# Two operand copies and a drain in the windowed attention of a four-block network: the copies from VectorE to ScalarE

## The chip, the cores and the metric

The kernel runs on one Trainium2 chip, on 8 cores. Each core runs the whole network on one of the 8 sequences; no core talks to another. The metric is the device time in microseconds of the slowest core. The engines are named as in the profile: PE (TensorE matmul), PEld (its weight load), DVE (VectorE), ACT (ScalarE), POOL (GpSimd) and SP (SyncE, which only issues DMAs here).

## The reference

Four blocks, each followed by a LayerNorm over a residual: a gated linear recurrence, a ternary linear layer, a full attention with relative positions, and last (`_L1_ffn_ref`) two transformer layers with windowed attention. The change lies in the windowed attention of these two layers (per core 2048 tokens, 8 heads of 64):

```python
def local_attention(q, k, v):
    b, h, n, d = q.shape
    w = n // WINDOW                       # WINDOW = 512, so 4 windows
    bq = q.reshape(b, h, w, WINDOW, d) * QK_SCALE
    ...
    bk, bv = (look_around(bk), look_around(bv))   # window and the one before it
    sim = jnp.einsum('bhwid,bhwjd->bhwij', bq, bk)
    mask = (i < j) | (i > j + WINDOW) | (j == -1)
    sim = jnp.where(mask, -jnp.finfo(sim.dtype).max, sim)
    attn = jax.nn.softmax(sim, axis=-1)
    out = jnp.einsum('bhwij,bhwjd->bhwid', attn, bv)
    return out.reshape(b, h, n, d)
```

## The kernel before

The program is one hand-ordered list of instructions for each engine, with semaphores. `p.op(engine, ...)` puts an instruction at the end of that engine's queue, `p.wait(engine, sem, value)` a wait, `p.drain(engine)` a drain (the engine goes on when its earlier instructions are through), `p.dma(engine, ...)` a DMA issue. An engine takes its queue strictly in order.

`build_block3` is the last block. For each of its two layers (`L`) it makes q, k and v, rotates q and k, transposes v into the tiles `VEL`, and then runs the windowed attention over 8 heads and 4 windows: `iters`, 32 iterations of (h, w), h outermost. Two sets of operand buffers alternate by b = idx % 2 (`ke_ap`: keys, 128 x 1024, in `wj` or `vex`; `qe_ap`: queries, 128 x 512, in `wj`). Row 64 of the keys is 1 and row 64 of the queries holds the negative row maximum, so that one matmul gives score minus maximum. An iteration, in the order of its code:

- *copies*: keys (L1645 for w = 0: 64x512; L1649 for w of 1 to 3: 64x1024) and queries (L1651: 64x512) from the `hb` tiles into `ke_ap` and `qe_ap`, on DVE, then a memset of row 64 of the queries (L1653, token `cpq`), for which PE waits
- *pass 1*: for four tiles of 128 queries, scores (L1674) and the mask as an added constant (L1679) into `pm` on PE, and the row maximum on DVE (L1683). The negation of the four maxima (L1689) follows on DVE
- *maxima to a row*: SP writes them to DRAM (four DMAs into `sc_amax`; all issues have line L49), POOL waits for these and reads them back as one row into `qe_ap` (one DMA)
- `attn_tail()` of the iteration before: the context matmuls (L1609, PE, behind POOL's select), the reciprocal of the row sum (L1614), a cast (L1616) on DVE, a broadcast matmul (L1618), a copy of the context (L1622, ACT) and the product (L1628, DVE)
- *pass 2*: PE waits for the row and for the product of the tail, opens the accumulation (L1705), and computes transposed scores, 8 key tiles (4 for w = 0), alternating two banks of `pb` (L1717); ACT takes the exponential of each (L1728)
- *select*: POOL zeroes the masked entries, two instructions (L1733, L1737), only the second for w = 0

`last_p2b[b]` is the token of the last pass 2 matmul of the iteration two before, the last reader of the same buffers.

Of the kernel before, what the change touches and what calls it, by code (L numbers as in the profile page):

```python
# [9 lines left out]
AF = mybir.ActivationFunctionType  # L10
# [1232 lines left out]
def build_block3(p, es, B):  # L1243
# [19 lines left out]
    s_tr = p.sem("s_tr")  # L1263
    s_ve = p.sem("s_ve")
    s_se = p.sem("s_se")
# [86 lines left out]
    for L in range(2):  # L1352
# [42 lines left out]
        for j in range(4):  # L1395
            p.op("vector", lambda q, jj=j: q.memset(hsh[4 + jj][:, 0:1], 0.0))
            p.op("vector", lambda q, jj=j: q.tensor_copy(out=hsh[4 + jj][:, 1:T],  # L1397
                                                         in_=xr[4 + jj][:, 0:T - 1]),
# [51 lines left out]
        for (b0, ps) in ((0, pm), (4, pb)):  # L1450
            for nb in range(NB):
                for dt in range(4):
                    p.op("vector", lambda q, d=dt, b=b0, n=nb: q.tensor_tensor(
                        out=bfull[:, 0:512], in0=QKV[b + d][:, n * 512:(n + 1) * 512],
# [40 lines left out]
        for side in range(2):  # L1495
# [4 lines left out]
            for dt in range(4):  # L1500
# [14 lines left out]
                if prev_qp:  # L1515
# [3 lines left out]
                    out=prodscr[:, 0:T], in0=s2, in1=t1, op=OP.mult), s_ge)  # L1519
# [4 lines left out]
                for blk in range(4):  # L1524
                    r0 = 32 * blk
                    rin = r0 + 32 if blk % 2 == 0 else r0 - 32
                    p.op("vector", lambda q, a=r0, b=rin, s2=src, t2=TT2: q.tensor_tensor(
                        out=rotscr[a:a + 32, 0:T], in0=s2[b:b + 32, 0:T],
# [6 lines left out]
                    out=prodscr[:, 0:T], in0=prodscr[:, 0:T], in1=rotscr[:, 0:T], op=OP.add), s_ge)  # L1535
# [4 lines left out]
                    out=s2, in0=prodscr[:, 0:T], in1=pm[0:128, 0:T], op=OP.mult), s_ve)  # L1540
# [6 lines left out]
        for vd in range(4):  # L1547
            for tt in range(NTT):
# [9 lines left out]
                for hh in range(2):  # L1558
                    h = 2 * vd + hh
                    p.op("vector", lambda q, t=tt, b=bank, h2=h, hh2=hh: q.tensor_copy(  # L1560
                        out=VEL[t][:, 65 * h2:65 * h2 + 64],
                        in_=pb[:, b * 512:(b + 1) * 512].bitcast(BF16)[:, 64 * hh2:64 * (hh2 + 1)]),
# [3 lines left out]
        for tt in range(NTT):  # L1566
            for h in range(LH3):
                p.op("vector", lambda q, t=tt, h2=h: q.tensor_copy(
                    out=VEL[t][:, 65 * h2 + 64:65 * h2 + 65], in_=onesbc[:]),
# [3 lines left out]
        def ke_ap(bb, r0, r1, c0, c1):  # L1573
            if bb == 0:
                return wj[0][r0:r1, 2048 + c0:2048 + c1]
            return vex[2][r0:r1, c0:c1]

        def qe_ap(bb, r0, r1, c0, c1):
            return wj[1][r0:r1, 2048 + 512 * bb + c0:2048 + 512 * bb + c1]
# [16 lines left out]
        last_p2b = [0, 0]  # L1596
# [3 lines left out]
        def attn_tail():  # L1600
            pd = st["pend"]
            if pd is None:
                return
            h2, w2, fk = pd
            p.wait("tensor", s_ge, st["sel"])
            for kt in range(fk, 8):
                ktt = 4 * w2 + kt - 4
                p.op("tensor", lambda q, t=ktt, hh=h2, a=kt:
                     q.matmul(pb[0:65, 0:512], VEL[t][:, 65 * hh:65 * hh + 65], asl(a),  # L1609
                              start=False, stop=(a == 7)), s_tr)  # L1610
            st["av"] = p.sems["s_tr"].n
            p.wait("vector", s_tr, st["av"])
            p.drain("vector")
            p.op("vector", lambda q: q.reciprocal(out=ccrow, in_=pb[64:65, 0:512]))  # L1614
            p.drain("vector")
            rb = p.op("vector", lambda q: q.tensor_copy(out=rbrow3, in_=ccrow), s_ve)  # L1616
            p.wait("tensor", s_ve, rb)
            p.op("tensor", lambda q: q.matmul(pb[0:64, 1536:2048], onesbr[0:1, 0:64],  # L1618
                                              rbrow3, start=True, stop=True), s_tr)
            rbc = p.sems["s_tr"].n  # L1620
            p.wait("scalar", s_ve, rb)
            p.op("scalar", lambda q: q.activation(out=ctxs, in_=pb[0:64, 0:512],  # L1622
                                                  func=AF.Copy), s_se)
            ctok = p.sems["s_se"].n
            p.wait("vector", s_tr, rbc)
            p.wait("vector", s_se, ctok)
            p.drain("vector")
            st["ctx"] = p.op("vector", lambda q, hh=h2, a=512 * w2: q.tensor_tensor(  # L1628
                out=xb[4 + hh // 2][64 * (hh % 2):64 * (hh % 2) + 64, a:a + 512],
                in0=ctxs, in1=pb[0:64, 1536:2048], op=OP.mult), s_ve)  # L1630
            st["pend"] = None

        iters = [(h, w) for h in range(LH3) for w in range(NW3)]
        for idx, (h, w) in enumerate(iters):
            b = idx % 2
            hb0 = 64 * (h % 2)
            qtile = QKV[h // 2]
            ktile = QKV[4 + h // 2]
            q0 = w * 512
            if last_p2b[b]:  # L1640
                p.wait("vector", s_tr, last_p2b[b])
            p.drain("vector")
            if w == 0:
                p.op("vector", lambda q, o=ke_ap(b, 0, 64, 512, 1024), kt=ktile, r0=hb0:
                     q.tensor_copy(out=o, in_=kt[r0:r0 + 64, 0:512]))  # L1645
            else:
                p.op("vector", lambda q, o=ke_ap(b, 0, 64, 0, 1024), kt=ktile, r0=hb0,
                     a=(w - 1) * 512:
                     q.tensor_copy(out=o, in_=kt[r0:r0 + 64, a:a + 1024]))  # L1649
            p.op("vector", lambda q, o=qe_ap(b, 0, 64, 0, 512), qt=qtile, r0=hb0, a=q0:  # L1650
                 q.tensor_copy(out=o, in_=qt[r0:r0 + 64, a:a + 512]))  # L1651
            cpq = p.op("vector", lambda q, o=qe_ap(b, 64, 65, 0, 512):
                       q.memset(o, 0.0), s_ve)  # L1653
            p.wait("vector", smb[b], smb[b].n)
            redtok = {}
            p.wait("tensor", s_ve, cpq)
            for qt in range(4):
                base = (qt % 2) * 1024
                if qt >= 2:
                    p.wait("tensor", s_ve, redtok[qt - 2])  # L1660
                lq = qe_ap(b, 0, 128, qt * 128, (qt + 1) * 128)
                if w >= 1:
                    segs = [(0, 128, cnL), (128, 384, None), (512, 128, cnR)]
                    rlo = 0
                else:
                    segs = ([(512 - qt * 128, qt * 128, None)] if qt > 0 else []) + \
                           [(512, 128, cnR)]
                    rlo = 512 - qt * 128
                for si, (r0, nlen, cn) in enumerate(segs):
                    last = (si == len(segs) - 1) and cn is None  # L1670
                    p.op("tensor", lambda q, o=pm[:, base + r0:base + r0 + nlen], l=lq,
                         r=ke_ap(b, 0, 128, qt * 128 + r0, qt * 128 + r0 + nlen),
                         sp=(cn is None):
                         q.matmul(o, l, r, start=True, stop=sp),  # L1674
                         s_tr if last else None)
                    if cn is not None:
                        p.op("tensor", lambda q, o=pm[:, base + r0:base + r0 + nlen],
                             c2=cn, idb=identb:
                             q.matmul(o, idb[:], c2[:], start=False, stop=True),  # L1679
                             s_tr if si == len(segs) - 1 else None)  # L1680
                p1tok = p.sems["s_tr"].n
                p.wait("vector", s_tr, p1tok)
                p.op("vector", lambda q, bs=base, r=rlo, qt2=qt, bb=b: q.tensor_reduce(  # L1683
                    out=mcs[bb][:, qt2:qt2 + 1].rearrange("p (a o) -> p a o", a=1),
                    in_=pm[:, bs + r:bs + 640].rearrange("p (a j) -> p a j", a=1),
                    axis=AX.X, op=OP.max), s_ve)
                redtok[qt] = p.sems["s_ve"].n
# [689 lines left out]
```

How the kernel before makes its waits and increments, by code:

```python
    def dma(self, eng, out, in_, sem):  # L47
        sem.n += 16
        self.on(eng, lambda q, o=out, i=in_, s=sem: q.dma_start(out=o, in_=i).then_inc(s.h, 16))
# [1 line left out]
    def wait(self, eng, sem, val=None):  # L51
        v = sem.n if val is None else val
        if v > 0:
            self.on(eng, lambda q, s=sem, vv=v: q.wait_ge(s.h, vv))
# [1 line left out]
    def op(self, eng, fn, sem=None, k=1):  # L56
        if sem is not None:
            sem.n += k
            self.on(eng, lambda q, f=fn, s=sem, kk=k: f(q).then_inc(s.h, kk))
            return sem.n
        self.on(eng, lambda q, f=fn: f(q))
        return None
```

## Time and profile before

| | us |
|---|---|
| median of 2 runs, slowest core | 10493.71 |
| lowest, highest of them | 10375.96, 10611.47 |
| the profiled execution, slowest core | 10416.0 |
| its span (core 7) | 10414.5 |

The profiled execution is the one that the rows come from. It is nearer to the lower of the two runs. By stage of the span on core 7: the first two blocks take about 1200 us, the full attention about 5070, and the last block the rest. Its two windowed attentions lie at about 6774 to 7580 and 8725 to 9530 us. In the rows, "busy" is the time in which an engine works on instructions, and the idle time before an instruction stands with what ended it ("<-releaser"). `x2` means two neighbouring instructions merged in one row.

### The profile page before, as it was taken

How to read it: one execution, taken by the hardware profiler on the slowest of the kernel's cores; microseconds unless marked ns; L12 is line 12 of the kernel's file. 1: busy time of each engine (PE TensorE's matmuls, PEld its weight loads, DVE VectorE, ACT ScalarE, POOL GpSimd, SP SyncE). 2: the span in 40 equal slices, each digit the busy share in tenths (PEclk: the TensorE clock that was granted, in tenths of full speed). 3: DMA queues.
4: the chain of work that ended last, by engine and by line, in shares of the span. 5: the costliest groups of instructions: out<-in, count | busy, mean ns of one | idle time of the engine just before them, and what ended most of it. 6: DMA issues, size and time to landing. Idle time of an engine off the chain costs nothing.

```text
span 10414.5 us, 59609 instructions; the slowest of 8 cores (10344.3 to 10414.5 us)
## 1 busy us (share of the span) xinstructions
PE 5304.8 (51%) x19111; PEld 2023.3 (19%) x19111; DVE 2706.1 (26%) x3977; ACT 1670.9 (16%) x3009; POOL 839.8 (8%) x813
## 2 busy tenths in 40 slices
PE   4352464555455555555545564233449843444794
PEld 2111121111111111111111121011114311111341
DVE  5756402000000000000000022633341135334314
ACT  2100011222222222222222200011101010111100
POOL 0000000000000000000000000211101102111010
PEclk7675785555555555555555576555568865556896
DMA  3000230111111111111111112000003210000231
GB/s 57 9 4 0 47 42 27 37 35 38 38 38 37 36 33 34 34 32 38 38 38 38 34 48 53 4 0 1 0 9 35 28 18 0 0 0 5 28 33 65
DMA packets 458421, 285.23 MB, mean 27 GB/s; under 512 B 307482, under 2 KB 403995, under 8 KB 454027
## 3 DMA queue, kind: packets, MB, share of 16 engines
q0 software_dynamic: 222240, 81.89, 6.9%
q1 hardware_dynamic: 180588, 120.34, 4.5%
q10 hardware_dynamic: 55296, 79.19, 2.1%
q8 instruction: 168, 2.75, 0.1%
q14 instruction: 129, 1.06, 0.1%
HBM read 227.39 MB, written 118.96 MB: 33 GB/s over the span
## 4 chain that ended last, share of the span: by engine, by line
PE 43%; DVE 17%; DMA 15%; ACT 12%; issue 6%; SPq 3%; DVEq 1%; POOL 1%; ACTq 1%; POOLq 0%; PEld 0%; PEldq 0%
DMA sc_amax<-amaxc 6%; ACT xb L1128 6%; PE pm L1133 6%; DMA sc_qre<-wm 5%; PE pm L1903 3%; PE pb L1924 3%; SPq L49 3%; DVE wm L971 2%; PE pm L1111 2%; PE pm L1425 2%; PE pb L1145 2%; PE pb L1969 2%; PE pm L1969 2%; PE pb L1717 2%; PE pm L1121 2%
## 5 line engine op out<-in xcount | busy, mean ns | idle before, releaser
L971 DVE RECIPROCAL wm<-pm 1x512 f32<-1x512 f32 x64 | 214.5, 3352 | 3976.4 <-PE pm L967 3976.4
L1128 ACT ACTIVATE xb<-pm 128x512 bf16<-128x512 f32 x1024 | 611.8, 597 | 1604.3 <-PE pm L1121 921.5
L1133 PE MATMUL pm<-xb,U 128*65 128x512 bf16 x576 | 339.6, 590 | 605.5 <-ACT xb L1128 605.5
L49 POOL DMA_DIRECT2D wj<-sc_qre x128 | 70.5, 553 | 4246.9 <-PE pm L1116 2149.3
L1011 PE MATMUL pb<-wj 128*128 128x512 bf16 x256 | 146.5, 585 | 507.9 <-ACT wm L1017 472.1
L1683 DVE TENSOR_REDUCE amaxc<-pm 128x1 f32<-128x640 f32 (+4 forms) x256 | 182.1, 740 | 729.1 <-PE pm L1679 727.7
L1728 ACT ACTIVATE xb<-pb 128x512 bf16<-128x512 f32 x448 | 243.1, 594 | 601.8 <-PE pb L1717 601.7
L1111 PE MATMUL pm<-qer,wj 128*128 128x512 bf16 (+4 forms) x576 | 307.7, 534 | 0.0
L220 PE MATMUL pm<-xb,wj 128*128 128x512 bf16 x512 | 144.3, 452 | 280.7 <-ACT U L231 258.3
L1121 PE MATMUL pm<-wj 128*128 128x512 bf16 (+4 forms) x576 | 286.9, 498 | 0.0
L1705 PE MATMUL pb<-wm,zbuf 1*65 1x512 bf16 x64 | 38.6, 603 | 483.7 <-DMA wj<-sc_amax 483.7
L1614 DVE RECIPROCAL wm<-pb 1x512 f32<-1x512 f32 x64 | 214.5, 3352 | 225.7 <-PE pb L1609 224.7
L1133 PE MATMUL pm<-xb 128*65 128x512 bf16 x256 | 155.4, 607 | 215.3 <-ACT xb L1128 215.3
L1133 PEld LDWEIGHTS pm<-xb,U 128*65 128x65 bf16 x576 | 74.5, 129 | 943.6 <-issue 943.6
L1171 ACT ACTIVATE xb<-pb 128x384 bf16<-128x384 bf16 (+1 forms) x256 | 101.4, 482 | 959.8 <-PE pb L1160 959.8
L1903 PE MATMUL pm<-xb,wm 128*128 128x512 bf16 (+1 forms) x704 | 192.7, 399 | 99.1 <-DVE xin L1851 99.1
L1017 ACT ACTIVATE wm<-pb 128x512 f32<-128x512 f32 x256 | 152.9, 597 | 548.6 <-DMA sc_qre<-wm 520.3
L1425 PE MATMUL pm<-xb,wm 128*128 128x512 bf16 x384 | 112.7, 421 | 217.8 <-DVE xin L1397 166.8
L1106 PE MATMUL pm<-identf,wj 128*128 128x128 f32 (+1 forms) x256 | 93.6, 396 | 246.3 <-DMA wm<-sc_qre 246.3
L49 POOL DMA_DIRECT2D wm<-l1f_w x152 | 128.1, 850 | 1049.9 <-PE pm L1903 529.4
L1145 PE MATMUL pb<-xb,onesbc 128*1 128x512 bf16 (+4 forms) x576 | 200.3, 521 | 0.0
L1133 PE MATMUL pm<-xb,vex 128*65 128x512 bf16 x192 | 116.6, 607 | 161.6 <-ACT xb L1128 161.6
(435 smaller groups left out, 9478.7 us busy)
## 6 DMA issues: line engine op xcount, KB each, us to landing
sc_qre<-wm ACTq DMA_DIRECT2D x256, 256.0 KB, 2.0
xb<-sc_e SPq DMA_DIRECT2D x256, 128.0 KB, 2.3
wm<-l1f_w POOLq DMA_DIRECT2D x116, 256.0 KB, 4.3
sc_xspill<-xr SPq DMA_DIRECT2D x16, 1024.0 KB, 14.4
wm<-W_qkv POOLq DMA_DIRECT2D x48, 256.0 KB, 4.6
sc_e<-xb ACTq DMA_DIRECT2D x112, 96.0 KB, 2.0
sc_e<-xb SPq DMA_DIRECT2D x112, 96.0 KB, 1.9
xin<-x SPq DMA_DIRECT2D x16, 512.0 KB, 4.0
```

What stands on the lines that cost most here:

```text
L49: self.on(eng, lambda q, o=out, i=in_, s=sem: q.dma_start(out=o, in_=i).then_inc(s.h, 16))
L971: p.op("vector", lambda q, c2=ctxp: q.reciprocal(out=srow[0:1, 0:512], in_=c2[64:65, 0:512]))
L1111: q.matmul(o, l, r, start=s1, stop=s2), s_tr)
L1121: q.matmul(o, l, r, start=s1, stop=s2), s_tr)
L1128: q.activation(out=o, in_=i_, func=AF.Exp), s_se)
L1133: q.matmul(o, l, r, start=st, stop=False), None)
L1145: q.matmul(o, onesbc[:], r, start=False, stop=False), None)
L1425: q.matmul(o, l, r, start=st, stop=sp),
L1728: q.activation(out=o, in_=i_, func=AF.Exp), s_se)
L1903: q.matmul(o, l, r, start=st, stop=sp),
L1924: q.matmul(o, l, r, start=st, stop=sp),
L1969: q.matmul(o, l, r, start=st, stop=sp),
```

## The change

In each iteration the key and query copies move from DVE to ACT, as activations with `func=AF.Copy`. They stand at the same place of the program, ahead of pass 1. ACT now waits for `last_p2b[b]` as well, and PE waits, besides for the memset, for the last ACT copy (`cps`). The drain ahead of the copies and the drain ahead of the reciprocal in `attn_tail` are gone. The memset of row 64 stays on DVE.

```diff
             st["av"] = p.sems["s_tr"].n
             p.wait("vector", s_tr, st["av"])
-            p.drain("vector")
             p.op("vector", lambda q: q.reciprocal(out=ccrow, in_=pb[64:65, 0:512]))
...
             if last_p2b[b]:
+                p.wait("scalar", s_tr, last_p2b[b])
                 p.wait("vector", s_tr, last_p2b[b])
-            p.drain("vector")
             if w == 0:
-                p.op("vector", lambda q, o=ke_ap(b, 0, 64, 512, 1024), kt=ktile, r0=hb0:
-                     q.tensor_copy(out=o, in_=kt[r0:r0 + 64, 0:512]))
+                p.op("scalar", lambda q, o=ke_ap(b, 0, 64, 512, 1024), kt=ktile, r0=hb0:
+                     q.activation(out=o, in_=kt[r0:r0 + 64, 0:512], func=AF.Copy))
             else:
-                p.op("vector", lambda q, o=ke_ap(b, 0, 64, 0, 1024), kt=ktile, r0=hb0,
+                p.op("scalar", lambda q, o=ke_ap(b, 0, 64, 0, 1024), kt=ktile, r0=hb0,
                      a=(w - 1) * 512:
-                     q.tensor_copy(out=o, in_=kt[r0:r0 + 64, a:a + 1024]))
-            p.op("vector", lambda q, o=qe_ap(b, 0, 64, 0, 512), qt=qtile, r0=hb0, a=q0:
-                 q.tensor_copy(out=o, in_=qt[r0:r0 + 64, a:a + 512]))
+                     q.activation(out=o, in_=kt[r0:r0 + 64, a:a + 1024], func=AF.Copy))
+            cps = p.op("scalar", lambda q, o=qe_ap(b, 0, 64, 0, 512), qt=qtile, r0=hb0, a=q0:
+                       q.activation(out=o, in_=qt[r0:r0 + 64, a:a + 512], func=AF.Copy), s_se)
             cpq = p.op("vector", lambda q, o=qe_ap(b, 64, 65, 0, 512):
                        q.memset(o, 0.0), s_ve)
             p.wait("vector", smb[b], smb[b].n)
             redtok = {}
             p.wait("tensor", s_ve, cpq)
+            p.wait("tensor", s_se, cps)
```

## Rows read from the trace of the kernel before

**Rows 1.** The page, part 1: busy time of each engine and share of the span.

```profile
PE 5304.8 (51%) x19111; PEld 2023.3 (19%) x19111; DVE 2706.1 (26%) x3977; ACT 1670.9 (16%) x3009; POOL 839.8 (8%) x813
```

**Rows 2.** Windows: length, busy time of PE, PEld, DVE, ACT, POOL; clock, DMA share.

```profile
6774.00:7580.00 806.00, 318.60 (x1079) 117.20 (x1079) 278.57 (x351) 141.16 (x256) 123.03 (x88) 0.58 0.02 0
...
8725.00:9530.00 805.00, 328.27 (x1100) 120.92 (x1101) 283.00 (x357) 141.76 (x257) 122.89 (x88) 0.58 0.02 0
...
7139.00:7146.00 7.00, 5.51 (x16) 1.74 (x17) 0.00 (x0) 4.34 (x8) 0.00 (x0) 0.50 0.00 0
7146.00:7151.00 5.00, 3.06 (x19) 1.67 (x17) 3.61 (x5) 0.00 (x0) 3.83 (x2) 0.71 0.00 0
```

**Rows 3.** Waits, 6774 to 7580 us: who for whom, total us, times, longest.

```profile
POOL wj L49 <- DMA sc_amax<-amaxc: 444.8, 31, 52.5
...
PE pb L1705 <- DMA wj<-sc_amax: 249.2, 32, 13.2
...
PE pm L1674 <- DVE wj L1653: 14.5, 1, 14.5
```

**Rows 4.** Timeline of one iteration: start us, us, engine, line, operation, tiles, count, idle.

```profile
7131.75 0.42 DVE L1649 COPY vex<-hb 64x1024 bf16<-64x1024 bf16 x1
7132.10 0.28 DVE L1651 COPY wj<-hb 64x512 bf16<-64x512 bf16 x1
7132.52 0.48 DVE L1653 MEMSET wj<- 1x512 bf16 x1
...
7144.88 1.08 ACT L1728 ACTIVATE xb<-pb 128x512 bf16<-128x512 f32 x2 [0.34 <-PE pb L1717]
...
7145.07 0.31 PE L1674 MATMUL pm<-vex,wj 128*128 128x128 bf16 x1
...
7148.30 1.91 POOL L1737 TENSOR_SCALAR_AFFINE_SELECT xb<-xb 128x2048 bf16<-128x2048 bf16 x1
7148.44 0.31 PE L1679 MATMUL pm<-cnR,identb 128*128 128x128 bf16 x1
7149.77 0.47 DVE L1689 TENSOR_SCALAR amaxc<-amaxc 128x4 f32<-128x4 f32 x1
7150.36 0.59 PE L1609 MATMUL pb<-xb,wj 128*65 128x512 bf16 x2 [1.61 <-POOL xb L1737]
...
7157.22 0.68 DVE L1628 TENSOR_TENSOR xb<-wm,pb 64x512 bf16<-64x512 f32 x1 [0.97 <-PE pb L1618]
...
7163.86 0.49 POOL L49 DMA_DIRECT2D wj<-sc_amax  x1 [13.65 <-DMA sc_amax<-amaxc]
7165.79 0.60 PE L1705 MATMUL pb<-wm,zbuf 1*65 1x512 bf16 x1 [8.79 <-DMA wj<-sc_amax]
```

**Rows 5.** ACT: timeline rows, then one line's rows (duration ns min/median/max, starts, forms).

```profile
6405.65 2.06 ACT L1433 ACTIVATE hb<-pm 128x512 bf16<-128x512 f32 x4 [149.56 <-PE pm L1425]
6564.36 1.83 ACT L1464 ACTIVATE pm<-pm 8x2048 f32<-8x2048 f32 x1 [43.57 <-PE pb L1459]
6566.13 1.81 ACT L1465 ACTIVATE pb<-pb 8x2048 f32<-8x2048 f32 x1
...
L1728 ACT ACTIVATE xb<-pb x448: 591/594/598, 6792.7 to 9509.7; 128x512 bf16<-128x512 f32 x150
...
L263 ACT ACTIVATE U<-U,cmisc x8: 2001/2002/2004, 113.4 to 567.6; 128x2048 f32<-128x2048 f32 x8
...
L145 ACT CAST xb<-xr x128: 292/293/298, 34.1 to 80.4; 128x128 bf16<-128x128 f32 x128
```

**Rows 6.** Timeline: negations of other iterations (w 1, 2, 0) and one POOL issue.

```profile
6798.99 0.17 DVE L1689 TENSOR_SCALAR amaxc<-amaxc 128x4 f32<-128x4 f32 x1
...
7121.47 0.83 DVE L1689 TENSOR_SCALAR amaxc<-amaxc 128x4 f32<-128x4 f32 x1
...
7137.06 0.49 POOL L49 DMA_DIRECT2D wj<-sc_amax  x1 [14.79 <-DMA sc_amax<-amaxc]
...
7174.59 0.17 DVE L1689 TENSOR_SCALAR amaxc<-amaxc 128x4 f32<-128x4 f32 x1
```

## The prediction

> **What bounds the kernel now.** I read the page's busy line first: PE is busy 51% of the span, DVE 26%, ACT 16% [rows 1]. No engine is full, so a lighter DVE is worth something only where an engine waits for it. The change touches one stage, the windowed attention of `build_block3`. It runs once per layer, 32 iterations each, so 64 in all, and takes 806 and 805 us of the 10414.5 us span [rows 2]. In it DVE is busy 279 of 806 us.
>
> Next come the waits of that stage in the first layer. The largest is POOL waiting for the DMA of the row maxima to DRAM, 444.8 us in 31 waits, about 14 us each. Then PE waits at L1705 for the DMA that reads them back, 249.2 us, in all 32 iterations. PE waits for the last instruction of the copy group (the memset L1653) once, in the first iteration of the layer [rows 3]. So the loop that sets the time is: pass 1 of iteration i (L1674, L1679), the four maxima and the negation on DVE (L1683, L1689), the DMA out, the DMA back, the opening matmul L1705, pass 2 (L1717) with its exponentials on ACT (L1728), pass 1 of i+1. What lies beside it is free: the context tail (L1614 to L1628), and the copies.
>
> The timeline of one iteration shows where the copies lie. The DVE copies for the pass 1 at 7145.07 stand at 7131.75 and 7132.10, and their memset ends at 7133.00: 12 us early. PE starts that pass 1 right behind its own last pass 2 matmul, which is issued before the last two exponentials have ended: these end at 7144.88 + 1.08 = 7145.96, so pass 1 starts 0.89 us before ACT is free [rows 4]. I compared all 62 transitions between iterations of one layer on this core: the lead is about 0.9 us in every one, 1.2 in one.
>
> **The change, part by part.** *The two drains.* One stands ahead of the reciprocal, one ahead of the copies. Both lie in the tail on DVE. In rows 4 the tail's product ends at 7157.22 + 0.68 = 7157.90, and L1705 starts at 7165.79, released by the DMA: 7.9 us of cover. As L1705 is released by the DMA in all 32 iterations [rows 3], they are worth 0. Without the cover they would be worth the drain alone, under 0.1 us each.
>
> *The two copies leave DVE.* 0.42 and 0.28 us each iteration, hidden as shown: 0. Only in the first iteration of each layer does PE wait behind them; on ACT they can run while DVE still fills V, which gives back about 2 x 0.28, 0.6 us, twice: -1.2 us [rows 3, 4].
>
> *The two copies arrive on ACT.* Here the order of the queue decides. The copies of iteration i+1 are written after the exponentials of i, and ACT takes its instructions in order. So they start when the last exponential is through, and PE, which now waits for them too, can't start pass 1 ahead of that. What was hidden on DVE lands on the loop. The price needs the time of an ACT copy that this kernel never makes (64 x 1024 and 64 x 512, bf16, SBUF to SBUF). Nearest rows [rows 5]: four 128x512 activations in 2.06 us, one of them 0.60, so (2.06 - 0.60) / 3 = 0.487 from start to start, 0.11 less than the duration; 8x2048 starts its successor after 1.77 us, so 512 more elements cost (1.77 - 0.487) / 3 = 0.43. That gives 0.487 + 0.43 = 0.915 to the second copy's start, plus 0.60 for it, minus the 0.11 overlap at the front: 1.40 us from the last exponential's end to the copies' end. From above: SBUF sources take 0.293 at 128 elements and 2.002 at 2048, a line that gives 1.09 and 0.635 at 1024 and 512, with no overlap at all 1.73. With overlap these rows give 1.50. I take 1.45, between the two with overlap, since every queued pair of rows 5 overlaps. From an engine's end to the start of a matmul that waits for it: 7148.30 + 1.91 = 7150.21 to 7150.36, 0.15 [rows 4]. The shift of pass 1 is then 0.89 + 1.45 + 0.15 = 2.5 us; where w is 0 the first copy has 512 elements less, 2.1 us (the two ends: 2.44 and 2.77; 2.0 and 2.3).
>
> *A weighing against the skill.* The rows above show a queued ACT instruction starting before the one ahead has ended. The Trainium skill (VectorE: DVE Perf Modes, "The TRN2 errata") gives ScalarE from SBUF 224 cycles at 1.2 GHz plus one per element. An estimate from that page, with no overlap, is 1.04 and 0.61 us, and the whole sum below would be +150 instead of +139 us. The Trainium skill (Perfetto Trace Analysis, "Optimizing Scalar/DVE Operations") also says that a copy with a DVE performance mode is faster on DVE and that moving it pays if DVE is saturated. By that rule this change has no case, and DVE's share in rows 2 agrees.
>
> *What the shift gives back.* The negation L1689 takes 0.17 us undisturbed, but 0.47 when it meets the affine selects on POOL: it ends at 7149.77 + 0.47 = 7150.24, 0.03 after the select (7150.21) [rows 4, 6]. All transitions into w = 2 and 3 look so. The selects follow the exponentials and aren't moved, so a pass 1 that comes 2.5 us later finds them done: 0.30 us back. (Where PE's clock rose early enough the maxima were done sooner and the negation took 0.83, row 7121.47, so the most is 0.66.) Into w = 1 only one select ran, and into w = 0 the negation already takes 0.17 [rows 6]: nothing back.
>
> *What stands behind the waiting instructions.* On PE the context matmuls L1609 are queued behind pass 1. They start at 7150.36, behind the select, while pass 1's last matmul ended at 7148.75; 2.5 us later it ends at 7151.25, so they come under 1 us later, inside the 7.9 us. The loop's DMA moves 2.2 us, so that cover grows. On ACT the copies hold up only the context copy L1622, 10 us later. SP and POOL get no new work, and `last_p2b` is two iterations old.
>
> *PE's clock.* Pass 2 runs at 1.2 GHz (granted 0.50), and the clock rises in pass 1 (mean 0.71) [rows 2]. Now 2.3 us of idle time stand between the two. The pass 1 shown, with maxima done at 7149.77, begins at the low clock, and I price every later one so: 0 beyond the sum. Where the clock rose early the maxima were done 0.36 us sooner, which is what the negation at 7121.47 waited longer (0.83 against 0.47); a later pass 1 would keep that gain or lose it, and the low end of the sum holds it.
>
> **The sum**, per transition: 16 into w = 1 at 2.5, 32 into w = 2 and 3 at 2.5 - 0.3 = 2.2, 14 into w = 0 at 2.1, and the two first iterations: 40 + 70.4 + 29.4 - 1.2 = +139 us. With the low ends (2.44, 1.78, 2.0) it is 123, with the high ends (2.77, 2.47, 2.3) 154. Against the profiled execution's 10416 us: 10555, 1.3% more. The two runs shown lie at 10376 and 10611, median 10494, so the profiled one is near the lower.
>
> **Rivals.**
>
> *ACT waits for POOL (slower by over 2%).* DVE's negation waits until POOL's select is over [rows 4]. If an ACT copy did the same, the first (started before the select) would run and the second would wait for both selects, until 4.25 us after the last exponential: pass 1 then comes at 4.25 + 0.6 + 0.15 = 5.0, a shift of 5.9. Into w = 1, with one select, 3.8; the sum is 32 x 5.6 + 16 x 3.8 + 14 x 5.9 = - 1.2 = +322 us, 10738. It decides from +208 us on, 3.4 us for each transition. Against it: no row has ACT at work beside a select, so the trace is silent, but ACT shows no spread like the negation's anywhere (0.591 to 0.598 over 448 exponentials, rows 5). The Trainium skill (SBUF — State Buffer, "SBUF: two separate sides") holds that only DVE and GpSimd share a port pair and ACT never waits; no run shown here can test that. Chance 0.07, and 0.03 for other ways past 208 us (a copy twice as long as the rows say).
>
> *The DMA takes it up (not slower).* The DMA out is the largest wait and varies. If its landing were set by something other than its issue, a start 2.2 us later would land at the same time and the sum would be about 0: 10416. It needs a landing 2.2 us sooner after the issue in each iteration. From the negation's end to POOL's next issue it is 13.6 us in one iteration (7150.24 to 7163.86) and 14.8 in the one before it (7122.30 to 7137.06), and these two issues stand no round time apart [rows 4, 6]: the landing follows the issue. Chance 0.06.
>
> *DVE was the bound (faster).* Were the copies and drains on the loop, their removal would give 0.42 + 0.28 + 0.1, some 0.8 us x 62, 50 us: 10366. The single wait for L1653 per layer speaks against it. Chance 0.03, 0.02 of it for more than 2%, should a drain hold up more than its own length.
>
> **How the numbers follow.** The forecast has 0.81 of the chance, its own range is 10490 to 10660: the low end is the lower of the runs shown plus the sum's low end, 10376 + 123, less 9, the high end is their median plus its high end, 10494 + 154, plus 12. The 9 and the 12 stand for scatter in the DMAs (the two above differ by 1.2 us; 1.2 x the root of 62 is 9). That leaves out 0.19, so it is also the range. About 2% is what a measurement of this kernel can tell from no change, and the forecast lies inside: within 2% 0.88 (0.81, 0.06 and 0.01 of the last), slower 0.10, faster 0.02.
>
> **What would show it.** In the changed profile: two ACT rows at L1645/L1649 and L1651 right behind the last L1728, about 0.92 from start to start, 0.6 for the second; PE's L1674 waiting for ACT about 2.3 us in 62 of 64 iterations; no such wait in the first of a layer; L1689 at 0.17 nearly everywhere; POOL's wait for the DMA out about as long from its issue; both stages some 69 us longer and nothing else changed. It is wrong if the second copy starts after a select (rival one), if PE does not wait for ACT at L1674, or if the time from L1689 to POOL's issue shrinks (rival two).

## The result and the profile after

The changed kernel takes 10568.38 us (median of 11 runs, 10498.64 to 10725.45), the kernel before 10409.89 us (median of 10 runs). The ratio is 1.0155, with a 95% interval of 1.012 to 1.019: slower by 1.5%, within the 2%. Runs in which one die was disturbed are left out of this and all later ratios; the last kernel of the series below had two such runs of four, and its ratio comes from the other two, without an interval. The forecast was 10555 us and the ratio 1.013.

In the profiled execution (10571.2 us) core 1 is the slowest. It is not the core that was slowest before, so the table below compares each core with itself. First the waits of core 1 in its first windowed attention (who for whom, total us, times, longest). They answer to [rows 3], which are of core 7:

```profile
POOL wj L49 <- DMA sc_amax<-amaxc: 518.4, 32, 51.8
...
PE pb L1705 <- DMA wj<-sc_amax: 276.7, 31, 12.9
...
PE pm L1674 <- ACT wj L1650: 69.4, 31, 2.6
PE pm L1674 <- DVE wj L1652: 14.0, 1, 14.0
```

The third row is new: PE waits for the query copy on ACT in every iteration but the first of the layer, 2.2 us each. In the second layer it is 69.1 us in 31. POOL's wait in the first row is 525.0 us on core 7, longer than in [rows 3]. That fits a DMA that starts later behind selects that did not move: from the negation to pass 2 that core takes 15.54 us, where it took 15.37.

The timeline of one transition on that core answers to [rows 4, 5, 6]:

```profile
7067.73 1.09 ACT L1728 ACTIVATE xb<-pb 128x512 bf16<-128x512 f32 x2 [0.34 <-PE pb L1717]
7068.72 1.04 ACT L1648 ACTIVATE vex<-hb 64x1024 bf16<-64x1024 bf16 x1
7069.10 1.91 POOL L1733 TENSOR_SCALAR_AFFINE_SELECT xb<-xb 128x2048 bf16<-128x2048 bf16 x1 [8.50 <-ACT xb L1728]
7069.66 0.62 ACT L1650 ACTIVATE wj<-hb 64x512 bf16<-64x512 bf16 x1
7070.42 0.27 PE L1674 MATMUL pm<-vex,wj 128*128 128x128 bf16 x1 [2.30 <-ACT wj L1650]
...
7071.15 1.91 POOL L1737 TENSOR_SCALAR_AFFINE_SELECT xb<-xb 128x2048 bf16<-128x2048 bf16 x1
...
7075.08 0.17 DVE L1689 TENSOR_SCALAR amaxc<-amaxc 128x4 f32<-128x4 f32 x1
```

The exponentials end at 7067.73 + 1.09 = 7068.82. The key copy starts 0.10 us ahead of that, the query copy 0.94 us later and under POOL's select, and it ends at 7070.28. Pass 1 starts at 7070.42, 1.60 us after the exponentials, where it started 0.89 us before them [rows 4]. The negation now takes 0.17 us.

From rows like these I took the means over all 62 transitions of a core. "Loop" is the time from the first negation of a layer to its last, both layers together. "Negation to pass 2" holds the DMA out, the DMA back and L1705.

| | before, core 7 | after, core 7 | before, core 1 | after, core 1 |
|---|---|---|---|---|
| pass 1 against the last exponential's end | -0.90 | +1.53 | -0.90 | +1.53 |
| pass 1 to the negation's end | 4.64 | 4.47 | 4.63 | 4.47 |
| negation's own time | 0.38 | 0.17 | 0.40 | 0.17 |
| loop, both layers | 1524.8 | 1678.3 | 1527.6 | 1662.2 |

Over the six cores whose DMA wait did not change its character (more on that at the end) the loop grew from 1530.1 to 1669.8 us, +139.7. Cores 2 and 3 grew by 74 and 56 us only, because their second layer ran with a shorter DMA wait; over all eight cores the mean is +121. Core 7, the slowest before, grew by 80 us in span against 153.5 in the loops: before, 1176 us passed from the last reciprocal of its first loop to the first of its second, and after 1115, in code that the change does not touch. The rest of core 1's longer span lies in such code too. Windows of its last stretch, before and after (the clock is the third number from the end):

```profile
9430.00:10357.00 927.00, 642.84 (x2611) 267.68 (x2609) 321.93 (x334) 66.52 (x103) 94.47 (x91) 0.82 0.25 37
```

```profile
9565.00:10569.00 1004.00, 721.68 (x2608) 284.10 (x2606) 321.95 (x334) 66.51 (x103) 94.50 (x91) 0.74 0.23 34
```

Same instructions, 77 us longer, at a granted clock of 0.74 instead of 0.82. From the last reciprocal of the second loop to the end core 1 takes 893.6 us before and 971.9 after, core 4 893.7 and 893.9. So this part is the clock of that core in that execution, not the change.

### The profile page after: what moved, and what is told of

Its sections match the earlier page's. It is cut to its first block, busy times and chain, and to the rows that moved or that the text cites. A ratio compares the mean times of both kernels' runs of the same rounds, so it can differ in the third digit from the quotient of the medians.

```text
span 10569.6 us, 59605 instructions; the slowest of 8 cores (10440.3 to 10569.6 us)
## 1 busy us (share of the span) xinstructions
PE 5324.1 (50%) x19111; PEld 2026.0 (19%) x19111; DVE 2656.4 (25%) x3849; ACT 1759.4 (17%) x3137; POOL 839.7 (8%) x813
## 4 chain that ended last, share of the span: by engine, by line
PE 43%; DVE 17%; DMA 15%; ACT 13%; issue 6%; SPq 3%; POOL 1%; DVEq 1%; ACTq 1%; POOLq 0%; PEld 0%; PEldq 0%
DMA sc_amax<-amaxc 6%; ACT xb L1128 6%; PE pm L1133 6%; DMA sc_qre<-wm 5%; PE pm L1903 3%; PE pb L1924 3%; SPq L49 3%; DVE wm L971 2%; PE pm L1111 2%; PE pm L1425 2%; PE pb L1145 2%; PE pb L1969 2%; PE pm L1969 2%; PE pm L1121 2%; ACT wm L1017 1%
## 5 line engine op out<-in xcount | busy, mean ns | idle before, releaser
L1705 PE MATMUL pb<-wm,zbuf 1*65 1x512 bf16 x64 | 38.6, 603 | 561.7 <-DMA wj<-sc_amax 561.7
```

## The experiments

The theory: the whole loss comes from where the copies stand in ACT's queue. The rivals: ACT work as such costs; the drains or DVE's relief matter; ACT is held by POOL's select; the DMA wait absorbs a shift.

### The drains alone

```diff
             p.wait("vector", s_tr, st["av"])
-            p.drain("vector")
...
                 p.wait("vector", s_tr, last_p2b[b])
-            p.drain("vector")
             if w == 0:
```

> The kernel before with the two drains gone and nothing else. Theory (the copies' place in the ACT queue carries the whole loss): 0, within 15 us of the kernel before; pass 1 starts 0.9 us before the last exponential's end as before, and PE's wait for the DMA at L1705 stays about 250 us per layer. Rival (the drains held the loop): faster by up to 0.1 to 0.2 us in each of 62 iterations, some 10 us; or the removed drains let DVE run into POOL's selects and cost time, which would show as L1689 longer than 0.47 us.

The ratio is 1.0019 (0.9978 to 1.006). Pass 1 starts 0.90 us before the last exponential's end, as before. The drains cost nothing that can be measured. The rival's other sign, a longer negation, is there but small: one of 1.85 us on each core, the mean 0.43 us where it was 0.39, and from pass 1 to the negation's end 4.66 us instead of 4.63. On this chip the loop of the drains-only kernel is longer for another reason: from the negation to pass 2 it takes 16.4 to 16.7 us, where the first profile had 15.4 to 15.7. The kernel before is slower on it too, 10494.74 us in the median of 25 runs. So kernels are compared by their ratio or within one chip. The next three ran on the same chip as this one.

### Only the query copy on ACT

```diff
-                p.op("scalar", ... q.activation(out=o, in_=kt[r0:r0 + 64, ...], func=AF.Copy))
+                p.op("vector", ... q.tensor_copy(out=o, in_=kt[r0:r0 + 64, ...]))
```

> Only the query copy (64x512) is on ACT, the key copy is back on DVE; both drains gone. Theory (price by queue: what stands on ACT behind the last exponential): pass 1 starts at -0.11 + 0.62 + 0.15 = +0.66 us after the last exponential's end, in every iteration whatever w, a shift of 1.55 us; the negation falls to 0.17 us (-0.3 in 32 of 62), sum 62 x 1.55 - 9.6 = +86 us, ratio about 1.008. Rival (moving any copy costs a fixed wait between the engines, not the copies' length): the same shift of 2.4 us as in the full change, +139 us. Rival (ACT waits for POOL's select): the copy starts 2 us or more after the last exponential.

Pass 1 starts +0.69 us after the last exponential's end on all cores, against +0.66 expected and +1.53 with both copies. The ratio is 1.0066 (1.0016 to 1.0117), against 1.008. The rival with a fixed price for moving any copy is out. The wait for POOL is not put to the test here, since the one copy starts ahead of the select; the changed kernel's query copy started 0.56 us behind the select's start and ran at once, and so it is out by that profile. The timeline of core 7:

```profile
7105.25 1.09 ACT L1728 ACTIVATE xb<-pb 128x512 bf16<-128x512 f32 x2 [0.34 <-PE pb L1717]
7106.23 0.62 ACT L1650 ACTIVATE wj<-hb 64x512 bf16<-64x512 bf16 x1
7106.99 0.26 PE L1674 MATMUL pm<-vex,wj 128*128 128x128 bf16 x1 [1.35 <-ACT wj L1650]
```

### Two more copies on ACT

```diff
+            for r3 in (0, 64):
+                p.op("scalar", lambda q, r=r3, qt=qtile, r0=hb0, a=q0:
+                     q.activation(out=bfull[r:r + 64, 0:512], in_=qt[r0:r0 + 64, a:a + 512], func=AF.Copy))
             cps = p.op("scalar", ...
```

> The changed kernel with two more copies of the queries (64x512 each, into a tile that nothing reads) ahead of the query copy on ACT: the suspected cost, larger. Theory: each adds its start to start time, about 0.5 us, to the loop: +1.0 us x 62 = +64 us on the changed kernel, about +205 us on the kernel before, ratio about 1.020. Rival (some slack absorbs a late pass 1): less than 30 us on top of the changed kernel. Rival (ACT copies meet POOL's select): more than 1.0 us each, as the added copies run under the select.

The ratio is 1.0209 (1.0141 to 1.0278), against 1.020. Pass 1 starts +2.82 us after the exponentials: the two extra copies cost 1.28 us, not 1.0. The rows of a transition show why:

```profile
7118.24 0.63 ACT L1644 ACTIVATE wj<-hb 64x512 bf16<-64x512 bf16 x1
7118.78 1.25 ACT L1651 ACTIVATE bfull<-hb 64x512 bf16<-64x512 bf16 x2
7120.04 0.63 ACT L1653 ACTIVATE wj<-hb 64x512 bf16<-64x512 bf16 x1
```

Each extra copy takes 0.63 us from start to start, its whole duration (two in 1.26), while the first key copy gave way after 0.54. The overlap of 0.11 us that I read from PSUM sources [rows 5] does not hold between all copies from SBUF; why it holds for some is open. The rival that had more than 1.0 us for each copy, under POOL's select, is out. The loss follows the length of what stands on ACT behind the exponentials; nothing absorbs it.

### The same copies on ACT, earlier in its queue

```diff
             attn_tail()
+            if idx + 1 < len(iters):
+                cps_next = act_copies(idx + 1)
             p.wait("tensor", smg[b], smg[b].n)
```

`act_copies` holds the two activations, with their wait for `last_p2b`, for the given iteration; at the top of the loop `cps = cps_next`.

> The changed kernel with the ACT copies of iteration i+1 issued before the exponentials of iteration i, behind the context copy, where ACT idles some 10 us: same copies, same engine, same count, another place in the queue. Theory: no loss, within 15 us of the kernel before (pass 1 again 0.9 us ahead of the last exponential's end, L1689 again 0.38 us in the mean because it meets the selects). Rival (the work on ACT is what costs, wherever it stands): +139 us as in the changed kernel. Rival (DVE relief is worth something once the copies are hidden on ACT): faster than the kernel before by 0.7 us x 62 = 43 us.

The ratio is 1.0008 (0.9968 to 1.0049). The number of ACT copies is that of the changed kernel; the loss is gone. Core 7:

```profile
7090.42 0.59 ACT L1621 ACTIVATE wm<-pb 64x512 f32<-64x512 f32 x1 [11.37 <-DVE wm L1615]
...
7091.04 0.63 ACT L1642 ACTIVATE wj<-hb 64x512 bf16<-64x512 bf16 x1
...
7091.57 0.61 ACT L1647 ACTIVATE wj<-hb 64x512 bf16<-64x512 bf16 x1
...
7103.09 1.09 ACT L1739 ACTIVATE xb<-pb 128x512 bf16<-128x512 f32 x2 [0.34 <-PE pb L1728]
7103.28 0.31 PE L1683 MATMUL pm<-wj 128*128 128x128 bf16 x1
```

The copies end at 7092.18, in ACT's idle stretch, and pass 1 starts 0.90 us before the exponentials end. DVE is relieved here too, and it brings nothing: that rival is out as well.

### The loop without its DMA

The maxima reach their row without DRAM: the negation writes bf16, four matmuls with one weight column each (the identity moves) put the row in PSUM, and DVE copies it to row 64. The row was bf16 before as well.

```diff
-            for qt in range(4):
-                p.dma("sync", bass.AP(scb.tensor, scoff[b] + qt * 128, [[1, 128], [1, 1]]), mcs[b][:, qt:qt + 1], smb[b])
...
-            p.dma("gpsimd", qe_ap(b, 64, 65, 0, 512), bass.AP(scb.tensor, scoff[b], [[512, 1], [1, 512]]), smg[b])
+            for qt in range(4):
+                p.op("tensor", lambda q, o=pm[0:1, qt * 128:(qt + 1) * 128], l=mbf[b][:, qt:qt + 1],
+                     idb=identb: q.matmul(o, l, idb[:], start=True, stop=True), s_tr if qt == 3 else None)
+            p.wait("vector", s_tr, p.sems["s_tr"].n)
+            row_tok = p.op("vector", lambda q, o=qe_ap(b, 64, 65, 0, 512):
+                           q.tensor_copy(out=o, in_=pm[0:1, 0:512]), s_ve)
             attn_tail()
```

> The kernel before, with the maxima's way to a row changed: the negation writes bf16, four matmuls of one column each against the identity put the row in PSUM, and DVE copies it to row 64 of the queries. No DMA in the loop. Theory (the loop runs over the DMA out and back, 14.9 us of about 24.8): from the negation's end to L1705 some 1.3 us by itself, so the next bound is the context tail: select's end, context matmuls, reciprocal, product, which ends about 13.6 us after the last exponential; the period falls to about 20 us, -4.8 us x 62 = -300 us, ratio about 0.97. Rival (DMA wait hides another bound just as long): less than 60 us gained.

The ratio is 0.9621 (0.9561 to 0.9682), some 395 us less, and more than the 300 expected. From the negation to pass 2 it now takes 9.7 to 9.8 us. The next bound is the context tail, 0.7 us before pass 2.

The changed kernel with the same row through PE:

> The changed kernel (copies on ACT behind the exponentials) with the same row through PE. Theory: the context tail is now the bound and starts from POOL's select, which the copies do not move; pass 1 comes 2.4 us later, the context matmuls behind it only about 0.6 us later, so the copies on ACT cost only 0.3 to 0.8 us per iteration, 20 to 50 us on top of the run with the row through PE and the copies on DVE. Rival (the copies' cost is the same whatever the bound): 139 us on top of that run.

The ratio is 0.977 (0.9722 to 0.9817), so the copies behind the exponentials cost 0.0149, 155 us, in this kernel too. The theory's number, 20 to 50 us, is wrong and the rival's, 139, is right: the two intervals together leave 74 to 237 us, and the time from the first to the last negation, both layers together, grew by 137 to 144 us on cores 0, 4 and 7. The timeline of core 7 shows the link that I had overlooked:

```profile
7076.07 0.27 PE L1675 MATMUL pm<-wj 128*128 128x128 bf16 x1 [2.29 <-ACT wj L1651]
7076.71 1.91 POOL L1736 TENSOR_SCALAR_AFFINE_SELECT xb<-xb 128x2048 bf16<-128x2048 bf16 x1
7080.73 0.17 DVE L1690 TENSOR_SCALAR amaxc<-amaxc 128x4 bf16<-128x4 f32 x1
7081.05 0.59 PE L1695 MATMUL pm<-identb,amaxc 128*1 128x128 bf16 x4 [1.34 <-DVE amaxc L1690]
7081.56 2.77 PE L1610 MATMUL pb<-xb,wj 128*65 128x512 bf16 x6
```

The select is over at 7078.62, but the context matmuls (L1610) start at 7081.56. They stand on PE behind the four row matmuls, and these wait for the negation, which hangs on pass 1. I had put a waiting instruction ahead of the tail myself. To tell whether it was that, the next two kernels take the context matmuls ahead of the row matmuls (and let ACT copy the row):

```diff
+            tail_av()                 # context matmuls, before the row matmuls
             p.wait("tensor", s_ve, neg_tok)
             for qt in range(4):
...
-            attn_tail()
+            tail_rec()
+            tail_prod(st["pend"])
```

> Row through PE, copies on DVE, as the run with the row through PE, but PE takes the context matmuls ahead of the four row matmuls (which wait for the negation), and ACT copies the row. Theory: the tail is the bound and now hangs on POOL's select alone, not on the negation: context matmuls start at the select's end, 0.5 us sooner in most iterations, 20 to 30 us less than the run with the row matmuls first; ratio about 0.958. Rival: the row, now later, becomes the last thing pass 2 waits for, and the gain is gone.

> The same with the copies on ACT behind the exponentials, as in the changed kernel. Theory (the copies cost what they add to the chain that ends last): the context matmuls wait for the select or for pass 1, whichever is later; a pass 1 that comes 2.4 us later moves them 2.5 us in 16 transitions (into w = 1, one select), 0.9 us in 32 (w = 2, 3) and 0 in 14, so +65 to +70 us on the kernel of this order with the copies on DVE. Rival (a copy behind the exponentials costs 2.4 us wherever the bound is): +140 us.

With the copies on DVE the ratio is 0.9597 (0.9565 to 0.963), against about 0.958 expected, with the copies on ACT 0.9654 (0.9614 to 0.9694). The difference is 0.0057, 59 us, against 65 to 70 expected. A transition of the second kernel, core 7:

```profile
7060.10 1.91 POOL L1750 TENSOR_SCALAR_AFFINE_SELECT xb<-xb 128x2048 bf16<-128x2048 bf16 x1
...
7062.78 0.31 PE L1690 MATMUL pm<-cnR,identb 128*128 128x128 bf16 x1
7062.88 1.06 PE L1610 MATMUL pb<-xb,wj 128*65 128x512 bf16 x2
...
7064.11 0.17 DVE L1700 TENSOR_SCALAR amaxc<-amaxc 128x4 bf16<-128x4 f32 x1
```

The context matmuls start right behind pass 1, 0.87 us after the select's end and ahead of the negation; with the row matmuls first it was 2.94 us after the select's end. The intervals of the ratios overlap, but the profiles agree with it: from the first to the last reciprocal of the first layer it takes 582.8, 577.7 and 577.3 us on cores 0, 4 and 7 with the copies on DVE, and 609.1, 608.4 and 610.2 with the copies on ACT, +30 us a layer. In the pair with the row matmuls first it was 593.9 and 662.3 on core 7, +68. From the first to the last negation, both layers together, it is +68 to +77 us with the context matmuls first. So the same copies at the same place cost about half as much when PE has the context matmuls queued directly behind pass 1. ACT's copy of the row came in by the same step, so the order is not tested by itself; that it is the order is read from the two timelines.

### Taking the tail out of the way of pass 2

The row through PE, with L1705 removed: the first context matmul opens the accumulation, so pass 2 no longer waits for the tail's product.

```diff
-            if st["ctx"]:
-                p.wait("tensor", s_ve, st["ctx"])
-            p.op("tensor", lambda q: q.matmul(pb[0:65, 0:512], zbuf[0:1, 0:65], rbrow3, start=True, stop=False), None)
...
-                              start=False, stop=(a == 7)), s_tr)
+                              start=(a == fk), stop=(a == 7)), s_tr)
```

> The row through PE, copies on DVE, and L1705 gone: the first context matmul opens the accumulation, so pass 2 no longer waits for the tail's product. Theory: pass 2 follows right behind the context matmuls; period about 8.5 us to their end plus 6.7 of pass 2, some 15 us, -9.5 us x 62 = -590 us, ratio about 0.94. Rival (DVE, with about 9.5 us of work per iteration in order, becomes the bound): period 17 us or more, -480 us or less.

The ratio is 0.9506 (0.9464 to 0.9548), some 515 us less: between the theory's 590 and the rival's 480. Pass 2 starts 1.0 us before the product ends, right behind the tail's broadcast matmul: PE takes that first, and it waits for the reciprocal. The next kernel moves it behind the seventh matmul of pass 2:

```diff
                 prev_exp[pp] = p.sems["s_se"].n
+                if kt == 6:
+                    tail_prod(pd_prev)
```

> Row through PE, context matmuls first, accumulation opened by the first context matmul, and the tail cut in two: its broadcast matmul, which waits for the reciprocal, stands on PE behind the seventh pass 2 matmul instead of ahead of pass 2. Theory: PE no longer stands still for the reciprocal (4.1 us in the run without L1705); pass 2 follows the context matmuls, period 14.5 to 15 us instead of 17, another -130 to -160 us, ratio about 0.935. Rival (DVE with 9.5 us of work, in order, now ends last): less than 80 us.

The ratio is 0.9489 (0.9443 to 0.9535), not 0.935. The expected step didn't come, the rival's number (less than 80 us) is right, and the timeline of core 7 says what took its place:

```profile
7056.64 0.60 ACT L1738 ACTIVATE xb<-pb 128x512 bf16<-128x512 f32 x1
...
7057.43 1.91 POOL L1745 TENSOR_SCALAR_AFFINE_SELECT xb<-xb 128x2048 bf16<-128x2048 bf16 x1 [12.35 <-ACT xb L1738]
7057.54 2.08 DVE L1661 COPY wj<-hb 64x1024 bf16<-64x1024 bf16 x1
7059.47 1.92 POOL L1749 TENSOR_SCALAR_AFFINE_SELECT xb<-xb 128x2048 bf16<-128x2048 bf16 x1
7059.55 1.99 DVE L1663 COPY wj<-hb 64x512 bf16<-64x512 bf16 x1
7061.68 0.48 DVE L1665 MEMSET wj<- 1x512 bf16 x1
7062.31 0.27 PE L1686 MATMUL pm<-wj 128*128 128x128 bf16 x1 [5.77 <-DVE wj L1665]
```

The DVE copies are late now, behind the product, and each meets one of POOL's selects. The first ends 0.28 us after the first select (7059.62 against 7059.34), the second 0.15 us after the second (7061.54 against 7061.39). They take 2.08 and 1.99 us where they took 0.42 and 0.28 [rows 4]. It is so in both layers of this core: 31 of the 48 copies of 64x1024 meet a select, take 1.94 to 2.09 us and end 0.27 or 0.28 us after it; the other 17 take 0.42. PE waits for the memset behind them, here 5.77 us, so here the copies on DVE are on the loop. In the other kernels that have them on DVE pass 1 still starts 0.9 us before the exponentials end. The last kernel moves them to ACT, early in its queue, and sets the zero of row 64 behind the cast, two steps at once:

```diff
         for idx, (h, w) in enumerate(iters):
+            cps, cpq = cps_next, cpq_next
+            if idx + 1 < len(iters):
+                cps_next = act_copies(idx + 1)
...
             tail_rec()
+            if idx + 1 < len(iters):
+                cpq_next = row_zero(idx + 1)
```

> The kernel with the split tail, with the copies of iteration i+1 on ACT, issued at the top of iteration i (ACT idles there until the row), and the zero of row 64 set by DVE behind the cast. In the split-tail run the DVE copies met POOL's selects: 2.08 and 1.99 us in place of 0.42 and 0.28, and pass 1 came 5.1 us after the last exponential. Theory (in this kernel the DVE copies are on the loop and are held by the selects; ACT copies in an idle stretch are not): pass 1 again 0.9 us ahead of the last exponential's end, period from 18.9 to about 14 in the iterations with two selects, -230 to -310 us on the split-tail run, ratio about 0.92. Rival (DVE's other work, the maxima and the reciprocal, ends last anyway): less than 100 us.

The two runs that count took 9682.79 and 9701.9 us, against 10472.03, the median of 7 runs of the kernel before on the same chip: 0.926, with about 0.92 expected. (All four runs together have a median of 9767.79.) The split-tail kernel ran on another chip, so the ratios of the two are a poor measure of this step. The loop says how much is the copies: between the first and the last reciprocal of the first layer it takes 513.0 us in the split-tail kernel and 430.8 in this one (core 7), -82 a layer, -164 in all. That lies between the theory (-230 to -310) and the rival (under -100): the copies are off the loop, as pass 1 starts 0.92 us ahead of the last exponential's end again, and the rest of the expected gain did not come; what ends last then was not followed up. A transition on core 3:

```profile
7059.27 0.60 ACT L1755 ACTIVATE xb<-pb 128x512 bf16<-128x512 f32 x1 [0.47 <-PE pb L1744]
...
7059.76 1.04 ACT L1658 ACTIVATE wj<-hb 64x1024 bf16<-64x1024 bf16 x1
...
7060.06 1.91 POOL L1766 TENSOR_SCALAR_AFFINE_SELECT xb<-xb 128x2048 bf16<-128x2048 bf16 x1 [9.79 <-ACT xb L1755]
...
7060.71 0.61 ACT L1660 ACTIVATE wj<-hb 64x512 bf16<-64x512 bf16 x1
```

ACT's copies run under the select at their own length, 1.04 and 0.61 us. Over both layers of this core the 1024-wide copy spreads from 1.039 to 1.049 us. This kernel is faster than both kernels of the case.

### One DMA for the maxima

```diff
-            for qt in range(4):
-                p.dma("sync", bass.AP(scb.tensor, scoff[b] + qt * 128, [[1, 128], [1, 1]]),
-                      mcs[b][:, qt:qt + 1], smb[b])
+            smb[b].n += 16
+            p.on("sync", lambda q, o=bass.AP(scb.tensor, scoff[b], [[1, 128], [128, 4]]), i=mcs[b], s=smb[b]:
+                 q.dma_start(out=o, in_=i, allow_slow_non_contiguous=True).then_inc(s.h, 16))
```

> The kernel before with the maxima written by one DMA of 128x4 elements instead of four DMAs of 128x1: same 512 elements of 4 bytes to the same places. Theory A (the wait is the elements' own time): the DMA out lasts as long as before, the three saved issues of 0.45 us each give 1.3 us per iteration, -80 us. Theory B (each DMA has a fixed time that adds up): the wait falls by more than 3 us, -190 us or more. Theory C (the four DMAs ran side by side on different engines and one does not): longer, +100 us or more.

The ratio is 1.0013 (0.998 to 1.0046): no gain, and none of the three theories. The profiled execution looks like a gain on six of eight cores:

```profile
core 0: 10160.8 us, clock 0.640
core 1: 10185.9 us, clock 0.638
core 2: 10375.1 us, clock 0.639
core 3: 10379.2 us, clock 0.635
core 4: 10250.6 us, clock 0.635
core 5: 10221.9 us, clock 0.633
core 6: 10221.1 us, clock 0.632
core 7: 10241.1 us, clock 0.632
```

From the negation to pass 2 it takes 12.6 to 13.1 us on cores 0, 1 and 4 to 7, and 16.0 to 16.3 on cores 2 and 3. That is not the one DMA's doing alone, since four DMAs have the short wait too, at times: 12.71 and 12.22 us on cores 2 and 3 in the second layer of the changed kernel's profile. Nor is the span of such a pair much shorter. On this chip 11 of 40 pairs of cores stay under 10260 us with one DMA, the shortest at 10171 us; with four it is 4 of 48, the shortest at 10199. So one DMA may bring the short wait about more often, and when it comes it is hardly shorter; the metric takes the slowest core and sees neither. What sets a pair apart stands in the last section.

## Why the prediction was right

*The order of the queue.* "What was hidden on DVE lands on the loop" is shown by the copies moved to an earlier place in the same queue: 1.0008 instead of 1.0155, with the same number of copies.

*The price of an ACT copy.* I took 1.45 us from the last exponential to the copies' end and 0.15 to PE. The measured times are 1.46 and 0.14, pass 1 at +1.60. The parts were less exact than their sum: the query copy takes 0.61 to 0.62 and not 0.60, the key copy 1.042, the overlap at the front is 0.10, and from key copy to query copy 0.94 pass and not 0.915. For w = 0 pass 1 comes at +1.31, a shift of 2.2 us where I had 2.1. The estimates of 1.04 and 0.61 us from the Trainium skill (VectorE: DVE Perf Modes, "The TRN2 errata") agree with the measured 1.042 and 0.614. The sum of +150 us by them, made without overlap, was farther off than +139, since the copies do overlap at the front; in the run with two extra copies most did not.

*The negation's gain.* Forecast 0.17 us "nearly everywhere" and 0.3 us back in 32 transitions. It is 0.17 in 61 of 62 (0.3 in one), and pass 1 to the negation's end fell from 4.63 to 4.47 in the mean of the cores, 0.16; 0.3 x 32 / 62 is 0.155.

*PE's clock* was priced at 0, with a note that a later pass 1 could lose what an early rise gave. It did. Before, 76 of the 256 negations into w = 2 and 3 (all cores) took 0.8 us, and there the granted clock from pass 1's start to the negation was 0.81 in the mean; after, it is 0.52 in the mean and none takes 0.8. So the negation itself fell by 0.22 us in the mean (0.39 to 0.17), but pass 1 to the last maximum grew by 0.05 (4.15 to 4.20), 3 us in all. *The first iterations* gave 1.1 us back, for 1.2 forecast: PE's two waits for the memset fell from 28.8 to 27.7 us.

*The sum.* +139 us forecast, +139.7 on the six comparable cores, and 1.0155 (1.012 to 1.019) by the runs, which is 125 to 198 us. The runs tell the time of the slowest core, and in the profile 78 us of that core's growth lie outside the loops. That the mean of the cores meets the sum to a microsecond is luck: single cores grew by 126 to 154 us, because their DMA times scatter, and the two cores left out grew by 74 and 56.

*The drains and DVE's relief* were priced at 0, and the two runs agree (1.0019, 1.0008).

*The rivals.* "ACT waits for POOL": in the changed kernel's profile the query copy ran under the select at its own length, 0.61 to 0.63 us. "The DMA takes it up": negation to pass 2 is 15.37 us before and 15.54 after on core 7, so nothing was taken up. "DVE was the bound": out. The first rival's sum comes to +321 by its terms, not +322; nothing hangs on it.

*The DMA's scatter* was the weak term. I set 9 us for it, taking the iterations as independent. They are not: a pair of cores can be 200 us faster or slower as a whole, which the last section shows. The range held the time all the same.

## What to carry to other kernels

Before moving work to an idler engine, look at what stands ahead of it in that engine's queue and who waits for it. Here the copies had 12 us of cover on the busier engine and none on the idler one; the same copies, issued before the exponentials, cost nothing. The move pays once the copies are late on DVE and meet POOL, as in the last kernel, where ACT makes them an iteration ahead; whether it would pay there right behind the exponentials was not tried. And before writing a wait ahead of other work on PE, name what is queued behind it: with the row matmuls ahead of the context matmuls the ACT copies cost about twice as much.

## What the runs showed that was not expected

*Cores lock in pairs.* Cores 0 and 1, 2 and 3, 4 and 5, 6 and 7 have nearly the same span in almost every run, also where the pairs differ by 200 us. I took the difference between the negation's times on the two cores of a pair (each by its own trace; so there is an unknown constant), iteration by iteration:

| kernel, pair, layer | difference at the 4th, 17th, last iteration, us | negation to pass 2, us |
|---|---|---|
| before, 6 and 7, first | -4.4, -4.8, -4.4 | 15.87, 15.58 |
| before, 0 and 1, first | 4.4, 4.9, 4.8 | 15.88, 15.65 |
| changed, 2 and 3, first | 4.5, 0.8, 5.6 | 16.07, 16.04 |
| changed, 2 and 3, second | 12.5, 19.1, 25.9 | 12.71, 12.22 |
| one DMA, 2 and 3, first | -7.1, -6.2, -6.5 | 15.97, 15.75 |
| one DMA, 0 and 1, first | -12.8, -20.2, -19.6 | 12.70, 12.98 |
| one DMA, 6 and 7, first | -22.2, -21.4, -19.8 | 12.71, 12.60 |
| copies earlier, 0 and 1, second | 44.8, 48.3, 56.6 | 17.26, 16.43 |
| query copy only, 0 and 1, second | 46.2, 49.7, 45.3 | 17.01, 16.58 |

In all these profiles the wait is 12.2 to 14.4 us in the mean of some layers and 15.1 to 17.3 in the others, and both cores of a pair are on the same side. Where the difference stays at 4 to 7 us (0.8 once) the wait is long. The last two rows are no exception if iterations are counted apart: an iteration takes 26.4 us in the row of the earlier copies, and 48.3 is two of them less 4.5. But the short wait does not follow from the distance alone. With one DMA an iteration takes 21.9 us on cores 6 and 7, so a difference of 21 puts each negation of one core within 3 us of another negation of its partner, and the wait is short all the same. So the two levels and the lock are shown; what puts a pair on one or the other is open. In layer two of the changed kernel's profile the pair 2 and 3 had the short wait, and its loop took 751.4 and 734.6 us instead of about 830. What the two cores share was not tried, nor was a kernel that puts them out of step on purpose.

*A select on POOL holds a DVE copy.* Up to 1.7 us more for a copy of 0.28 us, as the split-tail kernel shows, and none for an ACT copy (0.61 to 0.63 us, under a select or not).

*The clock of the untouched last stretch.* 927 us at a granted clock of 0.82 and 1004 at 0.74, for the same instructions on core 1. It is as large as half of the effect studied here, which is why the loop was compared by itself.
